# Two transformer layers on one core: first-layer projections in 64-row halves, normalization on ScalarE, feed-forward in token-major form, stores in steps

## The edit

In the first layer the four projections, each a product of 128 rows by 512 columns, become products of 64 rows by 256 columns: rows 0 to 63 and rows 64 to 127 of the block matrix go to two banks, one of either ring. The normalized input is written by ScalarE (`x * rstd - mean * rstd`) in both layers, where VectorE wrote it; GpSimd computes the shift. The products of the feed-forward's receptance and value weights take the tokens as their stationary side, so that their result has tokens in rows, and the four transposes behind them (`FT`) and their copy fall away. The two mixed inputs share one subtraction. The slots of several pieces move. The four scattering stores of a step stand two slots apart, in both layers, where they followed each other.

```diff
+STORE_STEPS = 2
 WORK_USES = {
-    0: {"MT0": (2, 0, 0), "FR": (6, 0, 1), "FK": (9, 0, 1), "XT": (14, 0, 2), "FV": (15, 0, 1),
-        "OA": (16, 0, -1), "MT1": (19, 0, 0), "PJ0": (22, 0, 2), "PJ1": (24, 0, 2), "PJ2": (27, 0, 2),
-        "PJ3": (31, 0, 2), "MT2": (32, 0, 0), "FT": (35, 0, 1), "QT": (47, 1, 2), "OB": (49, 0, 0),
-        "MT3": (54, 0, 1), "KT": (59, 1, 2)},
+    0: {"MT0": (2, 0, 0), "FR": (6, 0, 1), "FK": (9, 0, 1), "XT": (14, 0, 2), "OA": (16, 0, -1),
+        "MT1": (21, 0, 0), "PJ0": (29, 0, 2), "PJ1": (31, 0, 2), "MT2": (33, 0, 0), "FV": (40, 0, 1),
+        "QT": (47, 1, 2), "OB": (49, 0, 0), "MT3": (51, 0, 1), "KT": (59, 1, 2)},
+SECOND_HALF = {"PJ0": "PJ0b", "PJ1": "PJ1b"}
 OTHER_WORK = {
-    0: {"MIX": (2, 1), "LN": (3, 2), "NORM": (7, 2), "VALUES": (15, 1), "POST": (21, -1),
-        "STORE": (26, -1), "SQUARE": (32, 2), "MEAN": (35, 2), "ROOT": (38, 2), "SCALE_QK": (43, 2)},
-    1: {"LN": (3, 2), "NORM": (18, 2), "BESIDE": (22, -1), "STORE": (34, -1)},
+    0: {"LN": (0, 2), "MIX": (2, 1), "NORM": (7, 2), "VALUES": (19, 1), "POST": (21, -1),
+        "STORE": (28, -1), "SQUARE": (32, 2), "MEAN": (35, 2), "ROOT": (38, 2), "SCALE_QK": (43, 2)},
+    1: {"LN": (3, 2), "NORM": (18, 2), "BESIDE": (22, -1), "STORE": (38, -1)},
...
 # TensorE
-                                mm(work, wrkv[:, n, :], (fa, fb)[n][:], start=True, stop=True).then_inc(full, 1)
+                            for t in range(NT):
+                                last = mm(work[:, P * t:P * t + P], fa[:, P * t:P * t + P], wrkv[:, 0, :],
+                                          start=True, stop=True)
...
-                            mm(work, wrkv[:, 2, :], fd[:], start=True, stop=True).then_inc(full, 1)
-                                mm(work, xnT[:, B.parity(2), 1 + P * t:1 + P * t + P],
-                                   wcat[:].rearrange("p a n -> p (a n)"), start=True, stop=True).then_inc(full, 1)
-                        if B.due("FT", slot):
...
+                            for t in range(NT):
+                                last = mm(work[:, P * t:P * t + P], fd[:, P * t:P * t + P], wrkv[:, 2, :],
+                                          start=True, stop=True)
+                            last.then_inc(full, 1)
+                        for n, name in enumerate(SECOND_HALF):
+                            if B.due(name, slot):
+                                banks = claim(name), claim(SECOND_HALF[name])
+                                if n == 0:
                                     taken_out("XT")
+                                for t in range(2):
+                                    for e in range(E):
+                                        rows, tokens = slice(HALF * e, HALF * e + HALF), 1 + P * (2 * n + t)
+                                        last = mm(banks[e][:, 2 * P * t:2 * P * t + 2 * P]
+                                                  .rearrange("p (a n) -> p a n", a=4),
+                                                  xnT[rows, B.parity(2), tokens:tokens + P], wcat[rows, :, rows],
+                                                  start=True, stop=True)
...
 # ScalarE
+                    if B.due("NORM", slot):
+                        act.wait_ge(s["pow_ln"], B.count(2, 2, 2))
+                        for t in range(NT):
+                            fn(xn[:, t, :], x_tile[:, t, :], ACT.Identity, scale=rstd[:, t:t + 1],
+                               bias=shift[:, t:t + 1]).then_inc(s["xn_done"], 1)
...
-                                fn(big[:, t, :], work, ACT.Copy).then_inc(taken, 1)
+                                    fn(big[:, 2 * n:2 * n + 2, :].rearrange("p t (a n) -> p t a n", a=4)
+                                       [:, :, :, HALF * e:HALF * e + HALF], work, ACT.Copy).then_inc(taken, 1)
...
 # VectorE
-                            v.tensor_scalar(xn[:, t, :], x_tile[:, t, :], mv[:, t, 0:1], rstd[:, t:t + 1],
-                                            ALU.subtract, ALU.mult).then_inc(s["xn_done"], 1)
...
+                            link(v.tensor_tensor(fd[:], xt[:, 1:T + 1], xt[:, 0:T], ALU.subtract), "mix_done", 3, 1, 1)
                             for n, mix in enumerate((fa, fb)):
-                                link(v.tensor_scalar(mix[:], xt[:, 1:T + 1], mu[:, n:n + 1], None, ALU.mult),
-                                     "mix_done", 4, 2 * n + 1, 1)
-                                v.scalar_tensor_tensor(out=mix[:], in0=xt[:, 0:T], scalar=mu[:, 2 + n:3 + n],
-                                                       in1=mix[:], op0=ALU.mult, op1=ALU.add
-                                                       ).then_inc(s["mix_done"], 1)
+                                v.scalar_tensor_tensor(out=mix[:], in0=fd[:], scalar=mu[:, n:n + 1], in1=xt[:, 0:T],
+                                                       op0=ALU.mult, op1=ALU.add).then_inc(s["mix_done"], 1)
...
 # GpSimd
+                    for t in range(NT):
+                        if B.after("STORE", slot, STORE_STEPS * t):
+                            store_rows(t)
...
+                        pool.wait_ge(s["pow_ln"], B.count(2, 1, 2))
+                        g.tensor_tensor(shift[:], mv[:, :, 0], rstd[:], ALU.mult).then_inc(s["pow_ln"], 1)
```

More of the change, by code:

```diff
@@ L254, in ring_uses @@
             if at == slot and body.has(off):
-                counts[layer, "full"] += 1
-                ring = int(name in BY_DVE)
-                add((layer, body.number, name), ring, layer, ("act_taken", "dve_taken")[ring], counts[layer, "full"])
+                for half in (name, SECOND_HALF.get(name)):
+                    if half:
+                        counts[layer, "full"] += 1
+                        add((layer, body.number, half), int(name in BY_DVE or half != name), layer,
+                            "dve_taken" if name in BY_DVE else "act_taken", counts[layer, "full"])
     return uses
@@ L356, in build @@
         rstd = sb("rstd", [P, NT])
+        shift = sb("minus_mean_rstd", [P, NT])
         sqr = sb("sqr", [P, NT, 2 * P])
@@ L375, in build @@
         wrkv = sb("wrkv", [P, 3, P])
-        mu = sb("mu", [P, 4])
+        mu = sb("mu", [P, 2])
         normw = sb("normw", [P, 2, HD])
@@ L709, in other @@
                     if layer == 0:
[L710 to L713, removed]
-                                mm(work, wrkv[:, n, :], (fa, fb)[n][:], start=True, stop=True).then_inc(full, 1)
+                        if B.due("FR", slot):
+                            work = claim("FR")
+                            pe.wait_ge(s["mix_done"], B.count(3, 2, 1))
+                            for t in range(NT):
+                                last = mm(work[:, P * t:P * t + P], fa[:, P * t:P * t + P], wrkv[:, 0, :],
+                                          start=True, stop=True)
+                            last.then_inc(full, 1)
+                        if B.due("FK", slot):
+                            work = claim("FK")
+                            pe.wait_ge(s["mix_done"], B.count(3, 3, 1))
+                            mm(work, wrkv[:, 1, :], fb[:], start=True, stop=True).then_inc(full, 1)
                         if B.due("FV", slot):
@@ L717, in other @@
                             pe.wait_ge(s["kact_done"], B.count(1, 1, 1))
-                            mm(work, wrkv[:, 2, :], fd[:], start=True, stop=True).then_inc(full, 1)
[L719 to L722, removed]
-                                    taken_out("XT")
-                                mm(work, xnT[:, B.parity(2), 1 + P * t:1 + P * t + P],
-                                   wcat[:].rearrange("p a n -> p (a n)"), start=True, stop=True).then_inc(full, 1)
-                        if B.due("FT", slot):
[L727 to L731, removed]
+                            for t in range(NT):
+                                last = mm(work[:, P * t:P * t + P], fd[:, P * t:P * t + P], wrkv[:, 2, :],
+                                          start=True, stop=True)
+                            last.then_inc(full, 1)
+                        for n, name in enumerate(SECOND_HALF):
+                            if B.due(name, slot):
+                                banks = claim(name), claim(SECOND_HALF[name])
+                                if n == 0:
+                                    taken_out("XT")
+                                for t in range(2):
[5 more added lines that the diff above has]
+                                                  start=True, stop=True)
+                                        if t == 1:
+                                            last.then_inc(full, 1)
                         for side, name in enumerate(("QT", "KT")):
@@ L854, in other @@
                             fn(fd[:], work, ACT.Relu).then_inc(taken, 1)
[L855 to L859, removed]
-                                fn(big[:, t, :], work, ACT.Copy).then_inc(taken, 1)
+                        for n, name in enumerate(SECOND_HALF):
```

(35 more changed lines are left out.)

## The program it belongs to

```python
# x: (16, 512, 128) float32; 16 heads of 8; two layers, each: x + attention(layernorm(x)) + feed_forward(layernorm(x))
def layernorm(x): return (x - mean(x)) / sqrt(var(x) + 1e-5)

def L0_attention(x):                     # per head of 8: low-rank maps W_DQ, W_UQ, W_DKV, W_UKV, W_QR, W_KR, W_O
    q_c = rms_norm(xh @ W_DQ.T @ W_UQ.T, q_norm_w);  q = concat(q_c, q_c @ W_QR.T)
    kv = xh @ W_DKV.T @ W_UKV.T;  k = concat(rms_norm(kv[..., :8], k_norm_w), xh @ W_KR.T);  v = kv[..., 8:]
    return softmax(causal(q @ k.T / sqrt(8))) @ v @ W_O.T

def L0_feed_forward(x):
    x_prev = shift_one_token(x)
    xr = mu_r * x + (1 - mu_r) * x_prev;  xk = mu_k * x + (1 - mu_k) * x_prev
    return sigmoid(xr @ W_r.T) * (square(relu(xk @ W_k.T)) @ W_v.T)

def L1_attention(x): ...                 # 16 heads of 8, with a bias by position, then w_proj and b_proj
def L1_feed_forward(x): ...              # weights composed from 32 low-rank primitives; gelu between two products
```

## Baseline

| | |
|---|---|
| device time, median of 3 runs | 1820.95 us (1817.0 to 1830.35) |
| profiled execution: time, and span in the trace | 1825.96 us, 1824.1 us |
| TensorE products busy | 1606.0 us, 88% |
| VectorE busy | 1445.2 us, 79% |
| ScalarE busy | 1287.8 us, 71% |
| GpSimd busy | 932.1 us, 51% |
| chain that ended last, by engine | TensorE 55%, VectorE 21%, ScalarE 10% |
| one step of the first layer | 50.8 us (the chain's line L1083 on tile fa starts at 413.99 and at 464.76) |

### Profiler output for the unedited kernel

How to read it: one execution, slowest core, us unless ns; L and a number is a source line. 1 busy time by engine, 2 the same in 40 slices (tenths; PEclk the granted TensorE clock), 3 DMA queues, 4 the chain that set the end, 5 groups by cost and what they waited for, 6 DMA issues and landing times.

```text
span 1824.1 us, 32723 instructions
## 1 busy us (share of the span) xinstructions
PE 1606.0 (88%) x11594; PEld 621.3 (34%) x11594; DVE 1445.2 (79%) x2571; ACT 1287.8 (71%) x2502; POOL 932.1 (51%) x1144
## 2 busy tenths in 40 slices
PE   4798898888888888889879999999999999999995
PEld 2453333333333333333323233232332323323231
DVE  4358778787877878878878888888888888898881
ACT  1227777666766666777667788877888888887885
POOL 2123545554455444555455565555665556564555
PEclk9759989898999989999989999999999999999999
DMA  8313323222223222213232222322222222222200
GB/s 269 58 35 65 71 58 70 55 64 69 71 71 65 70 67 70 71 47 78 63 56 59 55 56 56 59 59 54 56 50 65 59 61 57 54 54 59 60 18 18
DMA packets 133122, 116.36 MB, mean 64 GB/s; under 512 B 16856, under 2 KB 125664, under 8 KB 132960
## 3 DMA queue, kind: packets, MB, share of 16 engines
q1 hardware_dynamic: 126272, 100.64, 23.7%
q0 software_dynamic: 4096, 8.40, 1.4%
q10 hardware_dynamic: 2592, 5.24, 0.9%
HBM read 79.63 MB, written 33.55 MB: 62 GB/s over the span
## 4 chain that ended last, share of the span: by engine, by line
PE 55%; DVE 21%; ACT 10%; issue 4%; DMA 4%; SPq 2%; POOL 2%; another core or an unknown queue 0%; POOLq 0%; ACTq 0%; DVEq 0%
PE pv_acc L630 15%; PE scores_transposed L646 12%; ACT probs L941 5%; PE scores_transposed L774 4%; PE scores_for_max L667 3%; PE scores_transposed L724 3%; DMA stacks<-parts_scratch 3%; DVE maxs L1151 3%; DVE maxs L1178 3%; DVE maxs L1182 2%; DVE xn L1074 2%; PE scores_transposed L746 2%; PE scores_for_max L671 2%; PE scores_for_max L782 2%; PE scores_for_max L683 2%
## 5 line engine op out<-in xcount | busy, mean ns | idle before, releaser
L941 ACT ACTIVATE probs<-scores_transposed 128x512 f32<-128x512 f32 x1664 | 908.9, 600 | 234.7 <-PE scores_transposed L646 221.2
L646 PE MATMUL scores_transposed<-stacks 62*128 62x512 bf16 (+3 forms) x2048 | 575.4, 347 | 61.7 <-ACT probs L941 36.9
L1316 POOL TENSOR_TENSOR probs<-probs,near_bias 128x512 f32<-128x512 f32 x256 | 324.8, 1272 | 360.1 <-ACT probs L941 359.8
L630 PE MATMUL pv_acc<-probs,vals 128*32 128x512 f32 (+3 forms) x4096 | 485.4, 547 | 18.4 <-issue 9.7
L1151 DVE TENSOR_REDUCE maxs<-scores_for_max 128x2 f32<-128x1024 f32 x340 | 409.2, 1221 | 77.9 <-PE scores_for_max L667 75.7
L646 PEld LDWEIGHTS scores_transposed<-stacks 62*128 62x128 bf16 x2048 | 150.5, 94 | 625.6 <-ACT probs L941 298.1
L667 PE MATMUL scores_for_max<-stacks 60*128 60x512 bf16 x1024 | 324.6, 385 | 15.0 <-DVE maxs L1151 8.4
L671 PE MATMUL scores_for_max<-stacks 60*128 60x512 bf16 (+3 forms) x1024 | 262.4, 315 | 37.1 <-DVE maxs L1179 27.0
L1182 DVE TENSOR_REDUCE maxs<-scores_for_max 128x1 f32<-128x512 f32 x256 | 175.0, 684 | 90.8 <-PE scores_for_max L683 79.4
L1154 DVE TENSOR_REDUCE maxs<-scores_for_max 128x1 f32<-128x512 f32 x344 | 226.4, 684 | 25.7 <-PE scores_for_max L667 23.0
L1290 POOL TENSOR_SCALAR_AFFINE_SELECT probs<-probs 128x512 f32<-128x512 f32 x256 | 166.9, 667 | 139.1 <-ACT probs L941 138.6
(11 more groups left out here) (129 smaller groups left out, 2031.4 us busy)
## 6 DMA issues: line engine op xcount, KB each, us to landing
stacks<-parts_scratch SPq DMA_DIRECT2D x768, 64.0 KB
parts_scratch<-parts SPq DMA_DIRECT2D x64, 384.0 KB, 2.6
x_tile<-in_L_attn_x_dram SPq DMA_DIRECT2D x16, 256.0 KB, 2.8
probs<-in_fc_B_dram ACTq DMA_DIRECT2D x1, 4096.0 KB, 19.1
stage_a<-in_fc_A_T_dram SPq DMA_DIRECT2D x1, 4096.0 KB, 16.9
stacks<-mT SPq DMA_DIRECT2D x256, 4.0 KB
x_res<-in_L_attn_x_dram SPq DMA_DIRECT2D x16, 256.0 KB, 3.6
x_tile<-x_between_layers SPq DMA_DIRECT2D x16, 256.0 KB
```

The source lines that it names most:

```text
L630: last = mm(acc[VW * j:VW * j + VW, q0:T], columns[:, first:first + VW], probs[:, row, column:column + width], start=(kt == 0 and pu % PAI ...
L646: last = mm(st[:, bank, column:column + T - q0], ks[p][rows, h, P * kt:P * kt + P], qs[p][rows, h, q0:T], start=True, stop=True)
L941: fn(probs[:, row, :], st[:, B.use(("st", u, number)).bank, :], ACT.Exp, scale=SCALE).then_inc(s["exp_done"], 1)
L1316: g.tensor_tensor(diag, diag, near_bias[:, kt, :].unsqueeze(1).broadcast_to([P, G, P]), ALU.mult).then_inc(s["emul_pool"], 1)
```

## Timing with the edit

New time over old: 0.9608, so faster.

The changed kernel takes 1751.45 us against 1821.31 us, a ratio of 0.9608 (95% interval 0.9563 to 0.9653), 70 us less. The profiled execution took 1737.72 us, with a span of 1735.9 us.

The account below looks back on a forecast made before the run. No engine alone was taken to bound; first-layer waits alternate between VectorE and TensorE stretches. At most 2.8 + 1.6 + 0.8 + 0.7 = 5.9 us a step, half taken: 2.9 over 16 steps, 46 us, giving 1776 us (1748 to 1806).

Parts of the forecast that it names:

- From the VectorE stretch the normalization goes, 2.43 us: First layer, VectorE stretch of each step: normalization leaves VectorE, taking 2.43 us off the chain.
- The 0.4 us forecast for computing the two mixed inputs with one subtraction: First-layer VectorE mixing: one subtraction of about 0.7 us replaces two scalings, saving about 0.4 us a step.
- Projections: First-layer TensorE stretch: four 1.05 us projections become pairs of 64-row products; partly overlapping halves save some 1.6 us a step.
- The value product's 2.00 us become about 1.16, and the transposes' 0.69 us vanish: First-layer feed-forward on TensorE: value product shortens from 2.00 to about 1.16 us a step, transposes' 0.69 us go.
- Spaced stores ... off the path mostly: GpSimd: spacing the stores unblocks its masks, mostly off the path; no time was put on it.
- Half of the summed terms, 2.9 us a step: First layer: of at most 5.9 us a step, half was taken for partial overlap: 2.9 us over 16 steps, 46 us.
- The second layer as no change: Second layer: VectorE loses normalization, ScalarE gains four 0.278 us passes, 1.1 us a step; counted as nothing.
- The way to end slower, by ScalarE's added passes: Both layers: 1.1 us delays exponentials each step, projections do not overlap; 35 us, ending at 1856 us; slower chance 0.04.

## Afterwards

### Why the prediction had the time but not the reason

The forecast was 1776 us, 46 us less; measured were 1751.45 us, 70 us less. The direction held and the time lay in the range, but most of what was priced as the cause brought nothing, and the largest cause was not priced at all. That the time lay in the range is in good part luck: terms that brought nothing stood in for causes that were counted as nothing.

**The main cause is the order of the work, and first of all one number: the first layer's layer-norm statistics at slot 0 instead of 3.** With that alone, the kernel before went from 1825.98 to 1787.56 us (0.9794, interval 0.9741 to 0.9846), just over half of the 3.9%. All moved slots together gave 0.9722. With spaced stores and 64-row projections added, and nothing else, it was 0.9535 (0.9497 to 0.9574), no less a gain than the full change's (0.9608, 0.9563 to 0.9653); with these two parts but the old slots it was only 0.9842 (0.9789 to 0.9896).

How the late statistics cost time, as the traces show it: GpSimd waited 3.81 us for them, and its masks and squaring then ran in a row beside VectorE's normalization, whose four passes took 2.50 us a step (25.03 us in 10 steps), against 1.10 us with early statistics. TensorE starved meanwhile (0.78 of 2 us busy, one wait of 1.52 us for the row maxima behind the normalization), and its granted clock then fell to 0.50 for some 6 us. In the step shown the clock cost 0.94 us on the feed-forward's value product (2.00 against 1.06) and 0.88 us on the products of probabilities and values (1.87 against 0.99). These with 1.4 us of normalization make 3.2 us; the mean step shortened by 3.0 us. No run separates these three parts; their sizes are read from two traces. How the remaining slots share what lies between 0.9794 and 0.9722 wasn't tried, and the two intervals overlap.

**"From the VectorE stretch the normalization goes, 2.43 us": this step failed.** The 2.43 us on the chain were taken for work. Some 1.1 us were work, the rest was VectorE held up by GpSimd, and that ended by the order alone: with only the statistics moved, 48 passes took 332 to 349 ns each, where before they took up to 1093 ns. Taken to ScalarE, the work stayed on the chain, with 1.53 us. With normalization put back on VectorE, and the rest of the change kept, the kernel took 1744.35 us (0.9591), no more than with it on ScalarE. Whether the move to ScalarE would have ended the collision by itself, under the old order, wasn't tried; with the new order it was not needed. The 0.4 us forecast for computing the two mixed inputs with one subtraction did leave VectorE (46.6 us over 16 steps before, 40.4 after), but no run has it alone, and the kernel that had the whole gain (0.9535) did without it.

**Projections: right mechanism, overlap too small.** The forecast let 64-row halves overlap in part and saved 1.6 us a step. In the trace they overlap more: in the second pair of a step both halves start within 0.01 us of each other, in the first within 0.18 us, and TensorE's busy time for a step's projections went from 4.50 to 2.33 us. Of these 2.2 us, about 1.2 us a step reach the end, less than the forecast 1.6: with full products put back, at the new slots, the kernel took 1769.14 us, 0.9712, which is 19 us more by the ratios.

**"The value product's 2.00 us become about 1.16, and the transposes' 0.69 us vanish": failed.** With the feed-forward's old form and its transposes put back into the changed kernel, it took 1746.8 us (0.9596), no more than without them. The 2.00 us were the price of half clock: with only the statistics moved, the same product took 1.06 us at full clock, and in the changed kernel the old form takes 1.19 us a step (19.0 us over 16) and the new one 1.21 us (19.4 us over 16). The transposes' 0.69 us could come back at no cost that the runs show.

**"Spaced stores ... off the path mostly": true of the kernel before, false of the changed one.** Spaced alone they gave nothing (0.999, 0.9961 to 1.0019): in the step read from the kernel before, GpSimd had done its stores and still waited 1.05 us for VectorE. Put back in a row in the changed kernel they cost 32 us by the ratios (1775.75 us, 0.9783): there GpSimd's split of the row maxima, which TensorE transposes next, stands behind 4.9 us of stores and waits for nothing else, and TensorE waits for the split, 2.3 us a step; the changed kernel has no such wait in the stretch read (300 to 700 us).

**Half of the summed terms, 2.9 us a step: mis-sized.** In the profiled executions the first-layer step shortened by 5.5 us, by the medians by about 4.4 (70 us over 16 steps). Of the 5.9 us that were summed, 3.9 belonged to moves that brought nothing (2.4 of normalization, 1.5 of feed-forward), and the halving happened to leave 2.9. What was counted as nothing was worth more: the moved slots alone 2.8% of the time, about 3.2 us a step, and the spacing of the stores about 2.0 us a step once the rest was in place (these overlap with the other parts and don't simply add).

**The second layer as no change: held,** 811.6 us before and 813.2 us after, though ScalarE's four passes took 1.6 us a step (52.3 us over 32 steps) and not the forecast 1.1. With the normalization back on VectorE it took 811.4 us, so the move neither helped nor hurt there. The way to end slower, by ScalarE's added passes, didn't come.

### What to carry to other kernels

Before a duration on the chain is booked as work that can be moved, compare the same instruction elsewhere in the trace: if it is far shorter where another engine is idle, the time may be a wait, and here moving what collided was worth more than moving the work. When a diff moves slots as well, price each moved slot by what waits for it, and try the order alone first. A wait that is hidden in the kernel before (GpSimd's row of stores) can become the next limit once the rest is faster, so parts are undone in the changed kernel and done alone on the old one.

### What the runs showed of the hardware

VectorE's normalization pass (128 x 128 floats, one tensor with two scalars per row) took 332 to 349 ns with the statistics early (GpSimd idle in the step read) and up to 1090 ns beside GpSimd's masks and squaring. The four passes of one step of the kernel before were not slowed evenly: they took 332 ns, 662 ns twice and 1090 ns, and the slowed ones end about where a GpSimd instruction ends. The Trainium skill, "SBUF — State Buffer", section "Who interferes with whom", says that VectorE in a mode with two ports and GpSimd exclude each other for a whole instruction, and that this kind of VectorE instruction can enter such a mode when its operands allow it; the trace agrees with the exclusion, by these 332 and 1090 ns, but no run shows the mode itself. In float32, 64-row products on the two halves of the array, which write to two banks, ran side by side, a pair of 256 columns every 0.21 to 0.27 us, where 512 columns of 128 rows took 0.53 us an instruction (1.05 us for two).
